# Attention in fp32r pairs, then an MLP: the second half of y dealt out over iterations, and the first normalization on another engine

**Profile.** The page is one execution under the profiler, slowest core; times in us unless marked ns, Lnnn a source line. Parts: engine busy times, 40 slices in busy tenths (PEclk is TensorE's granted clock), DMA queues, the critical chain, the costliest instruction groups (busy, mean ns, idle before and its releaser), DMA issues.

```text
span 1846.3 us, 23741 instructions
## 1 busy us (share of the span) xinstructions
PE 1787.0 (97%) x8258; PEld 1475.2 (80%) x8258; DVE 1159.4 (63%) x2127; ACT 488.2 (26%) x807; POOL 595.4 (32%) x583
## 2 busy tenths in 40 slices
PE   9999999999999999989999999999999999999998
PEld 6787877878787887877788888888888888888886
DVE  3786868687796868779965445544554445544554
ACT  2232323233232323345222221222122222222121
POOL 1546546364655636365121102111121102110220
PEclk9999999999999999999999999999999999999999
DMA  7224141423315242448100111011100110011101
GB/s 248 64 77 140 57 153 63 142 68 104 94 63 151 65 142 74 129 161 280 58 23 23 46 45 45 0 45 45 45 10 35 45 45 30 16 45 45 45 1 46
DMA packets 75134, 139.24 MB, mean 75 GB/s; under 512 B 11616, under 2 KB 13920, under 8 KB 74592
## 3 DMA queue, kind: packets, MB, share of 16 engines
q1 hardware_dynamic: 75104, 138.85, 22.8%
HBM read 71.71 MB, written 33.55 MB: 57 GB/s over the span
## 4 chain that ended last, share of the span: by engine, by line
PE 75%; DVE 16%; issue 3%; DMA 3%; POOL 1%; ACT 1%; SPq 1%; DVEq 0%; POOLq 0%
PE psum L445 24%; PE psum L961 24%; PE psum L975 24%; DVE c_sum L762 2%; DMA v_prev<-zero_row 2%; DVE c_sum L766 1%; PE psum L480 1%; PE psum L946 1%; DVE rows L791 1%; DVE neg_max L757 1%; DVE rows L779 1%; DVE c_lo L771 1%; PE psum L553 1%; DVE v L727 1%; DVE w2t L236 1%
## 5 line engine op out<-in xcount | busy, mean ns | idle before, releaser
L961 PE MATMUL psum<-x1T_hi,weights 128*128 128x512 f32 x1024 | 404.4, 395 | 0.9 <-issue 0.9
L975 PE MATMUL psum<-w2t,hid_hi 128*128 128x512 f32 x1024 | 399.7, 390 | 4.7 <-DVE hid_lo L1061 4.7
L975 PE MATMUL psum<-w2t,hid_lo 128*128 128x512 f32 x1024 | 399.6, 390 | 0.0
L961 PE MATMUL psum<-x1T_lo,weights 128*128 128x512 f32 x1024 | 399.0, 390 | 0.0
L1059 DVE CAST hid_hi<-hid 128x512 fp32r<-128x512 f32 x256 | 123.1, 481 | 365.2 <-ACT hid L1010 365.2
L1010 ACT ACTIVATE hid<-psum,b_col 128x512 f32<-128x512 f32 x256 | 176.7, 690 | 657.7 <-PE psum L961 653.1
L1028 POOL TENSOR_TENSOR stage<-stage,b_row 128x512 f32<-128x512 f32 x64 | 91.3, 1458 | 474.4 <-DVE x1T_lo L1054 474.4
L975 PEld LDWEIGHTS psum<-w2t,hid_hi 128*128 128x128 f32 x1024 | 192.7, 188 | 46.1 <-issue 5.5
L975 PEld LDWEIGHTS psum<-w2t,hid_lo 128*128 128x128 f32 x1024 | 192.8, 188 | 40.2
L961 PEld LDWEIGHTS psum<-x1T_hi,weights 128*128 128x128 f32 x1024 | 192.5, 188 | 39.6 <-issue 1.3
L961 PEld LDWEIGHTS psum<-x1T_lo,weights 128*128 128x128 f32 x1024 | 192.4, 188 | 38.4
(11 more groups left out here) (89 smaller groups left out, 2752.5 us busy)
## 6 DMA issues: line engine op xcount, KB each, us to landing
rows<-x_in SPq DMA_DIRECT2D x64, 256.0 KB, 2.9
x_scratch<-rows SPq DMA_DIRECT2D x64, 256.0 KB, 2.0
stage<-x_scratch SPq DMA_DIRECT2D x16, 1024.0 KB, 5.7
out<-stage SPq DMA_DIRECT2D x15, 1024.0 KB, 4.4
stage<-xT_in SPq DMA_DIRECT2D x7, 2048.0 KB, 10.1
v_prev<-v SPq DMA_DIRECT2D x64, 224.0 KB, 2.5
v_next<-v SPq DMA_DIRECT2D x64, 224.0 KB, 2.5
stage<-w1T_in SPq DMA_DIRECT2D x4, 1024.0 KB, 8.1
```

What stands on the lines that cost most here:

```text
L961: mm = pe.matmul(main_ps[f % 2], w1t[:, d, f * P:(f + 1) * P], part[:, u, d, :], start=(d == 0 and part is x1T_hi), stop=(d == KD - 1 and ...
L975: mm = pe.matmul(out_ps[t], part[:, f % 4, t * P:(t + 1) * P], w2t[:, f, :], start=(f == 0 and part is hid_hi), stop=(f == KF - 1 and part ...
```

**Starting point.**

| what | value |
|---|---|
| median of 3 runs | 1847.33 us (1844.17 to 1849.98) |
| span of the profiled execution | 1846.3 us |
| PE busy | 1787.0 us (97%) |
| DVE busy | 1159.4 us (63%) |
| POOL busy | 595.4 us (32%) |
| ACT busy | 488.2 us (26%) |
| TensorE idle, 360 to 463 us | 5.3 us in 5 gaps |
| VectorE busy, 370 to 395 us | 23.4 of 25 us |

**Computes.**

```python
def attention(x, W_qkv, b_qkv, W_vconv):            # x: 8 x 1024 x 512, fp32
    q, k, v = split(x @ W_qkv + b_qkv, 3)
    A = softmax(where(tril, q @ k.T / sqrt(512), -inf))
    w0, w1, w2 = W_vconv.T                          # three taps for each column
    C = w0 * v_prev + w1 * v + w2 * v_next          # rows above and below
    return A @ C - diag(A)[:, None] * (w2 * v_next)

def ffn(x, W1, b1, W2, b2):                         # 512 -> 2048 -> 512
    # ternary(w) is w rounded to -1, 0, 1 at half the mean of |w|
    return gelu(x @ ternary(W1).T + b1) @ ternary(W2).T + b2

x = layernorm(x + attention(x, ...))
x = layernorm(x + ffn(x, ...))
```

**Modification.** The second half of y is computed one part at a time in iterations 0 to 3, in yT buffers for all 1024 rows. Tile it+1 of C is added up and split in iteration it; tile 0 ahead of the loop. Scores of tile it come ahead of the transposes of tile it-1. On ScalarE the exponential comes ahead of the copy of the transposed probabilities of the tile before. The first layer norm's last step, (row - mean) * rstd, moves from VectorE to ScalarE, as rstd * row + (-mean * rstd), with two more small operations on GpSimd. GpSimd prepares the taps two tiles ahead. The weights that the MLP needs are loaded in one go in the last batch, and the scratch for dynamic DMAs is set to 1024.

```diff
 def main_bank_order():
-    order = [("v", it) for it in range(LEAD)]
+    order = [("v", it) for it in range(LEAD)] + [("y", 0, e) for e in range(KD)]
     for it in range(NT):
-        if it % (NT // 2) == 0:
-            order += [("y", it // (NT // 2), e) for e in range(KD)]
         if it + LEAD < NT:
             order.append(("v", it + LEAD))
+        if it < KD:
+            order.append(("y", 1, it))
         if it >= 2:
             order.append(("av", it - 2))
...
-        yT_hi = sb(att, "yT_hi", [KD, HALF], F32R)
-        yT_lo = sb(att, "yT_lo", [KD, HALF], F32R)
+        yT_hi = sb(att, "yT_hi", [KD, S], F32R)
+        yT_lo = sb(att, "yT_lo", [KD, S], F32R)
...
 # SyncE, shifts of one v tile
-                if i >= 4:
-                    sp.wait_ge(rest_ready, b * NT + i - 3)
-                shift(v[:, i % 4, :], v_next[:, i % 4, :], 0, next_landed[i % 4])
                 if i:
                     sp.dma_start(v_next[P - 1:P, (i - 1) % 4, :], v[0:1, i % 4, :]).then_inc(
                         next_landed[(i - 1) % 4], 16)
+                if i >= 4:
+                    sp.wait_ge(rest_ready, b * NT + i - 3)
+                shift(v[:, i % 4, :], v_next[:, i % 4, :], 0, next_landed[i % 4])
...
 # TensorE
             def batch(b, last):
                 for i in range(LEAD):
                     v_tile(b, i)
+                for e in range(KD):
+                    y_part(b, 0, e)
                 for it in range(NT):
-                    if it % (NT // 2) == 0:
-                        y_half(b, it // (NT // 2))
                     if it + LEAD < NT:
                         v_tile(b, it + LEAD)
+                    if it < KD:
+                        y_part(b, 1, it)
+                    scores(b, it)
                     if it >= 1:
                         transposes(b, it - 1)
-                    scores(b, it)
                     if it >= 2:
                         values(b, it - 2)
...
 # ScalarE
+            def normalize(b, i):
+                act.wait_ge(rstd_ready, b * NT + i + 1)
+                act.activation(rows[:, i % 4, :], rows[:, i % 4, :], ACT.Identity,
+                               bias=neg_mean_rstd[:, i:i + 1], scale=rstd[:, i:i + 1]).then_inc(x1_ready, 1)
+
             def batch(b, last):
+                for e in range(KD):
+                    y_high(b, 0, e)
+                    if last:
+                        sum_abs(("y", 0, e))
+                c_high(b, 0)
                 for it in range(NT):
-                    if it >= 1:
-                        probs_hi(b, it - 1)
-                        scale_diag(b, it - 1)
+                    if it < KD:
+                        y_high(b, 1, it)
+                    if it >= 3:
+                        normalize(b, it - 3)
+                    if it + 1 < NT:
+                        c_high(b, it + 1)
                     act.wait_ge(max_ready, b * NT + it + 1)
                     ...
+                    if it >= 1:
+                        probs_hi(b, it - 1)
+                        scale_diag(b, it - 1)
...
 # GpSimd
             def batch(b, last):
-                taps_of(b, 0)
+                for i in range(LEAD - 1):
+                    taps_of(b, i)
                 for it in range(NT):
-                    if it >= 3:
-                        inv_std(b, it - 3)
+                    if it + LEAD - 1 < NT:
+                        taps_of(b, it + LEAD - 1)
                     if it >= 1:
                         rest(b, it - 1)
-                    if it + 1 < NT:
-                        taps_of(b, it + 1)
+                    if it >= 2:
+                        inv_std(b, it - 2)
...
 # VectorE
             def batch(b, last):
                 for i in range(LEAD):
                     v_out(b, i)
+                for e in range(KD):
+                    y_low(b, 0, e)
+                c_add(b, 0)
+                c_low(b, 0)
                 for it in range(NT):
-                    if it % (NT // 2) == 0:
-                        for e in range(KD):
-                            y_low(b, it // (NT // 2), e)
-                            ...
                     if it + LEAD < NT:
                         v_out(b, it + LEAD)
+                    if it < KD:
+                        y_low(b, 1, it)
+                    if it + 1 < NT:
+                        c_add(b, it + 1)
+                    row_max(b, it)
+                    if it + 1 < NT:
+                        c_low(b, it + 1)
                     if it >= 1:
                         row_scales(b, it - 1)
                         probs_low(b, it - 1)
-                    row_max(b, it)
-                    if it >= 3:
-                        normalize(b, it - 3)
-                    if it != NT // 2 - 1:
-                        c_add(b, it)
                     if it >= 2:
                         residual(b, it - 2)
-                    if it != NT // 2 - 1:
-                        c_low(b, it)
...
-    nc = bacc.Bacc("TRN2", target_bir_lowering=False, num_devices=1)
+    nc = bacc.Bacc("TRN2", target_bir_lowering=False, num_devices=1, dynamic_dma_scratch_size=1024)
```

More of the change, by code:

```diff
@@ L47 @@
 SUMS = 8
[L50 to L53, removed]
+STREAM_AT = {0: (0, 1), 1: (2, 3), 3: (4, 5), 5: (6,), 6: (7,), 7: (8,)}
+SUM_AT = {("y", 0, 1): (0,), ("y", 0, 2): (1,), ("y", 0, 3): (2, 3), ("exp", 1): (4, 5), ("exp", 2): (6, 7),
+          ("exp", 3): (8,), ("exp", 4): (9,), ("exp", 5): (10, 11), ("exp", 6): (12, 13), ("exp", 7): (14, 15)}
 NWQ = 4
@@ L124, in build @@
     identity = sb(ctx, "identity", [P])
-    pool_const = sb(ctx, "pool_const", [2])
+    pool_const = sb(ctx, "pool_const", [3])
     b1_col = sb(ctx, "b1_col", [KF])
@@ L131, in build @@
     rstd = sb(ctx, "rstd", [NT])
+    neg_mean = sb(ctx, "neg_mean", [NT])
+    neg_mean_rstd = sb(ctx, "neg_mean_rstd", [NT])
     wait_cell = sb(ctx, "wait_cell", [1])
@@ L203, in build @@
         hid_lo = sb(mlp_stack, "hid_lo", [4, CH], F32R)
+        hid = sb(mlp_stack, "hid", [2, CH])
+        sb(mlp_stack, "under_pT", [8, D])
         w_below = sb(mlp_stack, "w_below", [2, D])
-        hid = sb(mlp_stack, "hid", [2, CH])
     first_ps = tr_ps + out_ps[2:4]
@@ L289, in attention @@
         var_done = sem("var_done")
+        pow_done = sem("pow_done")
         rstd_ready = sem("rstd_ready")
@@ L336, in shifts @@
                 sp.dma_start(v_prev[0:1, i % 4, :], above).then_inc(prev_landed[i % 4], 16)
+                if i:
+                    sp.dma_start(v_next[P - 1:P, (i - 1) % 4, :], v[0:1, i % 4, :]).then_inc(
+                        next_landed[(i - 1) % 4], 16)
                 if i >= 4:
@@ L341, in shifts @@
                 shift(v[:, i % 4, :], v_next[:, i % 4, :], 0, next_landed[i % 4])
-                if i:
-                    sp.dma_start(v_next[P - 1:P, (i - 1) % 4, :], v[0:1, i % 4, :]).then_inc(
-                        next_landed[(i - 1) % 4], 16)
                 if i == NT - 1:
@@ L376, in batch @@
                     sp.wait_ge(score_full[(NT - 1) % 2], B * (NT // 2))
-                    load_w2(range(NWQ // 2))
+                    load_w2(range(NWQ))
                 store(b, NT - 3)
-                if last:
-                    wait_full(sp, b, ("av", NT - 1))
-                    load_w2(range(NWQ // 2, NWQ))
                 store(b, NT - 2)
@@ L432, in _ @@
                 load_rows(0, i, first=True)
-            sp.wait_ge(consts_set, 3)
+            sp.wait_ge(consts_set, 4)
             batches(sp, batch)
@@ L452, in main_free, with y_part @@
                 return s
-            def y_half(b, h):
+            def y_part(b, h, e):
                 pe.wait_ge(g_ready, KD)
@@ L458, in y_half @@
                 t = slice(h * HALF, (h + 1) * HALF)
-                for e in range(KD):
[L460 to L463, removed]
+                s = main_free(b, ("y", h, e))
+                o = slice(e * P, (e + 1) * P)
+                product(main_ps[s], [(w[:, d, o], r[:, d, t]) for d in range(KD) for w, r in (
+                    (g_hi, xT_hi), (g_hi, xT_lo), (g_lo, xT_hi))]).then_inc(main_full[s], 1)
             def v_tile(b, it):
@@ L492, in scores @@
                     pe.wait_ge(xT_ready, b * NXC + it * P // XC + 1)
-                q = slice(it % (NT // 2) * P, (it % (NT // 2) + 1) * P)
+                q = slice(it * P, (it + 1) * P)
                 ps = score_ps[it % 2][:, score_at(it):]
@@ L576, in split_x, with y_high @@
                 act.copy(xT_hi[:, :, t], xT_raw[:, :, t]).then_inc(xhi_done, 1)
-            def batch(b, last):
-                for it in range(NT):
-                    if it % (NT // 2) == 0:
[L581 to L589, removed]
-                    if it >= 1:
-                        probs_hi(b, it - 1)
-                        scale_diag(b, it - 1)
+            def y_high(b, h, e):
+                wait_full(act, b, ("y", h, e))
```

(64 more changed lines are left out.)

**Forecast.** TensorE was taken to bound the attention stage, but not alone, with VectorE behind its gaps. Six batches +13 us, first and last batch -4, tail -2, overlapping gaps -3: about +4, 1851 us, range 1822 to 1871.

**Outcome.** Change in run time: +0.91%.

The changed kernel takes 1861.25 us (median of 4 runs, 1859.36 to 1867.97), the one before 1846.55 us on the same chips: a ratio of 1.0091, interval 1.0070 to 1.0112, so 14.7 us slower. The profiled execution has a span of 1857.6 us, 11.3 us more than the one before. It is the fastest execution of the four, 1.9 us under their median, so the trace shows a little less than the whole loss.

What follows compares the result with a forecast made beforehand.

Steps and rivals of the forecast that it cites:

- the six batches ahead of the last: Attention in these batches: TensorE gaps of 7.4 us replace 5.3, 2.1 us times six batches, +13 us.
- -2 for the tail: Tail after attention: gains 2 us from normalizations that no longer stand ahead of the ternary weights.
- taken off for gaps that overlap: Whole kernel: 3 us subtracted from the forecast loss because some gaps overlap.
- ScalarE's normalization: Attention loop: normalizing on ScalarE frees VectorE only from iteration 3 on, where TensorE is mostly the limit already; no size.
- the first and last batch have no late taps and win 2 us each, and the tail 2 more: First and last batch: no late taps, 2 us won each (-4); tail: 2 us gained from moved normalizations.
- Late taps at the start of each batch: Batch start: C tile 0 ahead of v's tile 3 on VectorE; TensorE waits 4.4 us, then 3 us more.
- VectorE needing 10 us for iteration 2: Iteration 2 on VectorE: 9.2 us from v to v, 10 with y_low, so y's last part waits 3 us more.
- The wait for the exponentials: Attention, one batch: scores ahead of transposes remove TensorE's 3.4 us wait for the exponentials.
- The forecast's way to 1825 us: VectorE's c additions run closer to their fast instances, gaps shrink to 2 us a batch; faster by over 0.3%: chance 0.36.

**Why the prediction was right in its total and wrong in its terms.**

The change made the kernel 14.7 us slower, 1861.25 against 1846.55 us. The forecast was 1851 us with a range of 1822 to 1871 us, slower the likeliest. The time lies in the range, but by luck: the forecast put the loss into the six batches ahead of the last, where the profiles show none, and gains into the last batch and the tail, where the whole loss is.

| where | forecast, us | profiled, us |
|---|---|---|
| ahead of the first batch | 0 | -2.0 |
| first batch | -2 | -1.7 |
| the six batches ahead of the last | +13 | -1.8 |
| last batch and MLP | -2, and -2 for the tail | +16.8 |
| taken off for gaps that overlap | -3 | |
| sum | +4 | +11.3 |

**The main cause: 1 MB pieces of MLP weights ahead of shifted rows in the last batch.** C, the operand of the attention's last product, needs each row of v together with the rows above and below it. SyncE fetches these by DMAs that shift v by a row, and GpSimd multiplies them with the taps. In the last batch SyncE also streams pieces of the MLP's weights, over which ScalarE sums |w|, from the same queue. The changed GpSimd prepares taps two tiles ahead, in order, ahead of the row statistics that the normalization needs. It waited 10.9 us at a 2 KB row that landed 8.6 us after its issue, behind 2 MB of weights; such rows take 1.7 us in the median. VectorE's C tile and ScalarE's normalization, both ahead of the exponential in their queues, waited with it, and TensorE stood idle for 4.6 us there. It stood idle for 5.4 us more for the MLP's first rows, whose load was issued 104.1 us after the last batch's first product, where the kernel before has 87.5. From that product to the end the kernel took 1099.7 us in place of 1082.8. With six of the streamed pieces left out it took 1084.7 us there and 1848.0 us in all, 13 us less, and the load of the first rows went out at 90.9 us. All else that the change does in the last batch and the MLP, the weights loaded in one go and the normalization on ScalarE included, is in that kernel too, and it is 1.9 us above the kernel before there.

In the kernel before, where the same 2 MB went out 10 us ahead of the next shifts, GpSimd's only wait for v_next in the last batch was 0.7 us; in the changed one, where they went out 3.2 us ahead of the row, such waits add up to 27.0. The change also issues two of the pieces one iteration earlier, but that is not the cause: with them back in their old iteration the kernel took 1863.8 us, and with them behind that iteration's shifts 1861.5 us. Both only moved the stall (4 us less each in the profile from the last batch's first product on): waits of 6.7 and 7.2 us appeared one iteration on.

Two things are not shown. The kernel before was not run without the pieces, so how much of the 15 us it would win too is open. And leaving the pieces out takes away their place in the queue and their traffic alike; with the pieces kept, none of the three other places tried was without a stall of GpSimd, 9.3 to 9.7 us at the longest. That the place counts is shown for another load: with the 2 MB load of x issued behind a 2 KB row and not ahead of it, the row landed in 2.8 us in place of 9.2 (medians over the eight batches).

The page "DMA: Bandwidth & Descriptors" of the Trainium skill, section "Queues, rings and completion order", says that each DMA engine takes descriptors in ring order, and that what SyncE sends shares one ring on each of them. The trace agrees: 2 KB behind 2 MB took 8.6 us.

About 7 of the 17 us are not idle time but slower work: TensorE is 6.6 us longer busy from the last batch's first product on (1069.0 against 1062.4 us) with the same products. After the 4.6 us of idle time the granted clock is 0.72 in the mean over 10 us, where the kernel before has 1.00: it is 0.50 up to 840.5 us and 1.00 from 840.6 us on. With the six pieces left out the busy time is 1063.3 us. The page "TensorE: Matmul & The Clock Gate" of the Trainium skill, Part 1, has the clock at 1.2 GHz for an idle engine and 2.4 GHz for a busy one. The trace agrees: 0.50 and 1.00 are these two levels, and 0.72 is a mean of both.

**The step that failed: that the first and last batch have no late taps and win 2 us each, and the tail 2 more.** The last batch and the tail lost 16.8 us where 4 of gain stood. The forecast saw shifts queue behind the next batch's x in every other batch, and took the last one for free of it, since no x is loaded there. It is the batch with the weights, and two pieces of them stand where x stands in the others. The trace of the kernel before had shown it: from the first product of the batch to the first multiplication with taps it took 18.2 to 21.0 us in the six batches ahead of the last and 22.6 us in the last, but 12.1 us in the first. For the first batch the taps were indeed early, but no gain is shown: it took 103.4 against 105.1 us, with a granted clock of 1.00 in its first 10 us against 0.78. A kernel with the same first batch that began it at 0.72 (the one with all pieces behind the shifts) took 106.5 us. The 2.0 us ahead of the first batch went in the same way, 23.2 us against 25.2, and 25.1 us in that kernel.

**Late taps at the start of each batch: right in kind, too large.** The forecast had TensorE wait 4.4 us for VectorE to empty the bank of v's tile 3, because C's tile 0 with its late taps moved ahead of it on VectorE, and 3 us for the residual of tile 0: gaps of 7.4 us in place of 5.3. In the six batches ahead of the last the trace shows 2.9 us in the mean (2.0 to 4.3), 1.6 us, and 1.1 us for the transposes' bank, which the forecast did not have: 5.6 in place of 5.1. It had taken one batch for all six. VectorE emptied that bank 27.9 to 30.3 us after the batch's first product, where the forecast had 30.4. Shorter busy time of TensorE outweighs the longer gaps: 105.2 us a batch in place of 105.5. So the +13 us of the forecast were -1.8, and in four kernels with the same six batches the profiles show between 1.6 us less and 6.7 us more than before.

**VectorE needing 10 us for iteration 2, and so being the limit: wrong.** From one v tile to the next VectorE took 8.2 to 8.6 us in that iteration, some of it waiting. With the load of x issued behind the first shifts the 17.5 us of waits for v vanished, the wait for the residual fell from 9.4 to 7.2 us, and the kernel took 1836.8 us, 24 us less. VectorE kept up once it started on time. The same edit took 17.5 us off the kernel before (1829.6 us): late taps were an old cost, 2.6 us a batch there and 4.3 in the new order.

**The wait for the exponentials does go,** as forecast: 16.1 us in six batches before, none after. With early taps in both, the new order is 2.0 us a batch faster. So the gain was there and was spent: in six batches on the late x, in the last batch on the weights.

**ScalarE's normalization** was not the cost: with it moved behind the exponential in ScalarE's queue the kernel took 1863.1 us.

The forecast's way to 1825 us, faster additions for C on VectorE, came in part: the two additions take 1.04 and 1.26 us in the mean where they took 1.29 and 1.36 (236 to 763 us), but the gaps stayed at 5.6 us a batch and did not shrink to 2.

What stays open: most of the 3 us between the timed difference (14.7 us) and that of the profiled executions (11.3 us), and 1.3 us a batch of TensorE's busy time by which the two orders differ with early taps.

**What to carry to other kernels.**

When an order is tightened so that an engine needs a small transfer earlier, look at what large loads stand ahead of it in the same queue, in every variant of the loop, the last pass above all, since loads for the next stage hide there. Put bulk loads behind the small transfers on which the next iteration hangs: here one such edit, the load of x behind the first shifts, was worth more (17.5 us before the change, 24 us after) than the whole reordering. It is no cure by itself when small transfers follow in every iteration: the weights behind one tile's shifts stood ahead of the next one's. Two forecasts that miss in opposite directions can meet the time, so a stretch-by-stretch table is worth making even when the total fits.

**What the runs showed of the hardware.**

A 2 KB DMA behind 2 MB of weights on the same queue took 8.6 us to land, against a median of 1.7 us for such rows; a 2 KB DMA behind the 2 MB load of x took 9.2 us in the median, and 2.8 us with x issued behind it.

Idle gaps can cost more than their length. Of the changed kernel's six batches the one with a granted clock of 0.97 took 107.7 us and had TensorE 101.4 us busy; the three at 1.00 took 103.5 to 105.5 us with 98.6 us busy, for the same 481 recorded matmuls. The length of the gaps alone does not decide it: the batch at 0.97 had 6.2 us of waits, and one of those at 1.00 had 6.9. With the waits for v at the start of the batch removed every one of the six ran at 1.00 and within 0.2 us of 101.
